# Attention worked in the order of chunks of 512 tokens, its projections done inside the loop of steps instead of ahead of it

## The chip, the core and the metric

One Trainium2 chip, one of its cores. The metric is the device time of one execution in microseconds (us); less is better.

## What is computed

One block over 2,048 tokens of 128 channels: half a mixture-of-experts FFN, attention, half an FFN. Each part reads a layernorm of its input.

```python
x = x + 0.5 * ffn(layernorm(x), ...)      # 8 experts, top 1, 128 -> 512 -> 128
x = x + attn(layernorm(x), ...)           # attn itself returns its input + ...
x = x + 0.5 * ffn(layernorm(x), ...)      # the same weights again
# attn(x): h = 8 heads of d = 16
xn = layernorm(x) * ln_g + ln_b
q, k, v = heads(xn @ Wq.T), heads(xn @ Wk.T), heads(xn @ Wv.T)
q, k = rope(q), rope(k)
attn = softmax(causal(q @ k.T / 4))
qp, kp = q[..., :3] @ head_dirs, k[..., :3] @ head_dirs        # one number per head and token
geo_attn = softmax(causal(qp[:, None] * kp[None, :]))
out = attn @ v + head_scales * (geo_attn @ v - attn @ v)
return x + out @ Wo.T
```

So each head has two causal softmaxes over the same keys, and both need the largest score of each query ahead of the exponential.

## The kernel before

The program is a row of blocks; a block ends when all engines have ended their part of it.

**`ffn` (first)** loads the input and the weights, routes the tokens, gathers their rows by expert, works 23 blocks of 128 rows, and scatters them to DRAM. Then SyncE reads the result back in four loads of four tiles (`k.x_back`). A tile is 128 tokens, a group (`g`) or chunk (`c`) is 512 tokens: four of either.

**`project`** works the front of attention for all 16 tiles. Two layernorms follow each other (L192 statistics, L204 and L213 the normalised rows, both inside `layernorm`), each over all tokens. GpSimd adds the residual (L767). For each group TensorE turns the rows (L831) and projects them to q, k and v with tokens on partitions (L842), ScalarE copies the results out (L804, L805), VectorE and GpSimd apply the rotation (L879, L775, L776, L886), form the dot products with `head_dirs` (L889, L891), and every q and k is split into three bfloat16 parts whose sum is the float32 number (L813, L882, L815, L782). TensorE turns the parts (L857), they are copied out (L820, L898) and stored to DRAM (L758, `parts_dram`). `load_parts` (L679) reads them back so that for each head six products of parts lie below each other: `k.qt` and `k.kt` have 96 rows of products and 3 rows for the shift.

**`lay_out`** waits for `project`. It finds the running maximum of the key dots over all 2,048 tokens (L995 to L1022), writes the rows of the second softmax, turns them (L972) and copies them out to `k.gq` and `k.gk` (L985, L1033), while the last three groups of `load_parts` land.

**`attend`** is a loop of 160 steps. A step is one pair of heads, one chunk of queries and one tile of keys; a unit is all steps of one pair and chunk, of 4, 8, 12 or 16 steps for chunk 0, 1, 2 or 3. The units stand in the order of pairs, and within a pair of chunks:

```python
STEPS = [(pair, c, j) for pair in range(NPAIR) for c in range(NCH) for j in in_order(c)]
```

In a step TensorE makes both kinds of scores for two heads (L1167, L1188, and the causal mask on the diagonal at L1171, L1183), ScalarE takes both exponentials (L1267, two instructions for each step), and TensorE multiplies by v (L1221). After a unit VectorE copies the sums out, TensorE turns them, VectorE divides and mixes (L1321 to L1335).

The largest scores of a unit are found ahead of it in a maximum pass: TensorE makes scores in `max_ps` (L1204), VectorE reduces them (L1301; on the diagonal L1304 and L1307), one such pair being an item. A unit has 8, 16, 24 or 32 items; then `finish_unit` (five small VectorE instructions, L1285 to L1290) and a "turn" item (L1208, L1316) give the shift, which SyncE stores as three rows of `k.qt` (L1275). The items of the first two units (26 with the turn of the first and second) are worked ahead of the first step and use six PSUM banks. The other 310 are handed out over the steps by `spread`: the turn of a unit is due four steps before the unit begins. TensorE and VectorE work them in one order, two banks alternating, and TensorE's program in a step is

```python
main_scores(st + 1)
run_items(step_items[st][:1], counts[st])
values(st - 1)
geo_scores(st + 1)
run_items(step_items[st][1:], counts[st] + 1)
```

Every engine works its own program in order. GpSimd has nothing to do in the loop, SyncE has only the stores of the shift.

**`mix_out`** multiplies by `Wo` and adds to `k.x`; **`ffn` (second)** follows, with the same weights still in SBUF.

Of the kernel before, what the change touches and what calls it, by code (L numbers as in the profile page):

```python
# [42 lines left out]
PRODUCTS = [(0, 0), (1, 1), (2, 0), (0, 1), (1, 0), (0, 2)]  # L43
KQ = len(PRODUCTS) * D
KS = KQ + PARTS
GR = PARTS * PARTS + PARTS
QUAD = 32
HALVES = H * QUAD // P


class Columns:


    def __init__(self, **widths):
        self.at, self.width = {}, 0
        for name, w in widths.items():
# [4 lines left out]
FC = Columns(ident=P, lane=P, blocks=NB, thresholds=NT, rank=E, token=1, tile=NT,  # L61
             cos=NT * D, sin=NT * D)
BC = Columns(ident=P, before=P, ones=P, future=P, future_t=P)


def float_constants():
# [14 lines left out]
    put("tile", np.arange(NT)[None])  # L81
    inverse = np.float32(1.0) / np.float32(10000.0) ** (np.arange(0, D, 2, dtype=np.float32) / np.float32(D))
    angle = np.arange(T, dtype=np.float32)[:, None] * inverse[None].astype(np.float32)
    cos = np.concatenate([np.cos(angle)] * 2, 1).astype(np.float32)
    sin = np.concatenate([-np.sin(angle), np.sin(angle)], 1).astype(np.float32)
    put("cos", cos.reshape(NT, P, D).transpose(1, 0, 2).reshape(P, NT * D))
    put("sin", sin.reshape(NT, P, D).transpose(1, 0, 2).reshape(P, NT * D))
# [3 lines left out]
def bf16_constants(bf16):  # L91

    t = np.zeros((P, BC.width), np.float32)
    q = np.arange(P)[:, None]
    k = np.arange(P)[None]
    for name, a in (("ident", q == k), ("before", q < k), ("ones", np.ones((P, P))),
                    ("future", np.where(k > q, NEG, 0.0)), ("future_t", np.where(q > k, NEG, 0.0))):
        o, w = BC.at[name]
        t[:, o:o + w] = a
    return t.astype(bf16)  # L100
# [29 lines left out]
class Kernel:  # L130


    def __init__(self, nc, ctx, arg):
# [8 lines left out]
        self.w2 = sb("w2", [P, E * F])  # L142
# [5 lines left out]
        self.cf = sb("cf", [P, FC.width])  # L148
        self.cb = sb("cb", [P, BC.width], BF16)

    def c(self, name, a=0, b=None):
        o, w = FC.at[name]
        return self.cf[:, o + a:o + (w if b is None else b)]

# [61 lines left out]
def ffn(k, tag, load, result):  # L216

    nc = k.nc
    with ExitStack() as ctx:
# [13 lines left out]
        routing = route(k, tag, load, sb, sem, banks, routed, rows_dram)  # L233
        running = experts(k, tag, sb, sem, banks, routed, rows_dram, x_dram, result is None)
# [18 lines left out]
        def _(dve):  # L253
            routing.vector(dve)
            running.vector(dve)

        @block.gpsimd
        def _(pool):
            running.gpsimd(pool)
# [22 lines left out]
def route(k, tag, load, sb, sem, banks, routed, rows_dram):  # L282
# [44 lines left out]
    def sync(sp):  # L327
        if load:
            load(sp, loaded)
        norm.wait(sp, NT // 4)  # L330
# [128 lines left out]
def experts(k, tag, sb, sem, banks, routed, rows_dram, x_dram, reload):  # L459
# [75 lines left out]
    def tensor(pe):  # L535
# [16 lines left out]
        def second_layer(b, e):  # L552
# [4 lines left out]
            for f in range(KF):  # L557
                last = nc.tensor.matmul(y_ps[n][:, 0:C], hT[n][:, f, :], k.w2[:, bass.ds(e * F + f * P, P)], start=(f == 0), stop=(f == KF - 1))  # L558
# [8 lines left out]
        pe.wait_ge(routed.digits_ready, 1)  # L567
        for b in range(NB):
# [55 lines left out]
def attention(k):  # L624
# [3 lines left out]
    with ExitStack() as ctx:  # L628
# [4 lines left out]
        k.share = sb("share", [P, H, 2])  # L633
        k.gk = sb("gk", [P, HALVES, T], BF16)
        k.gq = sb("gq", [P, HALVES, T], BF16)
        k.parts_dram = nc.dram_tensor("parts_dram", [2, PARTS, C, T], BF16, kind="Internal").ap()
        k.dots = sb("dots", [P, 2, NT, H])
        k.parts_stored = [ctx.enter_context(nc.semaphore(f"parts_stored{g}")) for g in range(NT // GB)]
        k.laid = [ctx.enter_context(nc.semaphore(f"laid{g}")) for g in range(NT // GB)]
        k.ones_laid = ctx.enter_context(nc.semaphore("ones_laid"))  # L640
        with ExitStack() as inner:
            k.qt = inner.enter_context(nc.sbuf_tensor("qt", [KS, H, T], BF16))
            k.kt = inner.enter_context(nc.sbuf_tensor("kt", [KS, H, T], BF16))

            k.va = inner.enter_context(nc.sbuf_tensor("va", [P, NT, H, 32], F32))
            with ExitStack() as storing:
                n_partsT = 2 * PARTS * GB * P
# [825 lines left out]
```

## Time and profile before

| | us |
|---|---|
| median of 3 runs | 694.58 (693.3 to 695.67) |
| the profiled execution | 691.55 |
| its span, first to last instruction | 689.8 |
| TensorE busy in the span | 536.0 (78%) |
| VectorE busy | 410.1 (59%) |
| ScalarE busy | 392.4 (57%) |
| GpSimd busy | 130.3 (19%) |
| mean granted TensorE clock | 0.885 |

The span runs from the first to the last instruction; the time of the same execution is 1.75 us longer. Busy times are sums over instructions; a busy engine need not be the one that others wait for. A granted clock of 1.00 is 2.4 GHz, 0.50 is 1.2 GHz.

### The profile page before, as it was taken

To read this page: it belongs to the slowest core of one execution; us is meant where nothing else is said; L and a number is where in the kernel's file an instruction comes from. 1 tells how busy PE (TensorE), PEld (TensorE's weight loads), DVE (VectorE), ACT (ScalarE), POOL (GpSimd) and SP (SyncE) were. 2 spreads that over 40 slices of the span, in tenths; PEclk is the share of its full clock that TensorE was granted. 3 is DMA by queue.
4 is the path that set the end of the run, shared out by engine and by line. 5 is a ranking of instruction groups with operands and counts; after the bars stand their busy time and mean duration, and the time that the engine had idled before them with its cause. 6 is when DMAs were issued, how large, how long until landed. Compare 5 with 4: busy or idle time off the path is not lost. (4 is left out here: it accounts for less than half of the span.)

```text
span 689.8 us, 10897 instructions
## 1 busy us (share of the span) xinstructions
PE 536.0 (78%) x3752; PEld 261.5 (38%) x3752; DVE 410.1 (59%) x1263; ACT 392.4 (57%) x648; POOL 130.3 (19%) x121
## 2 busy tenths in 40 slices
PE   3269921563358999999999999999999998535993
PEld 3259921242312332323333233332333122534993
DVE  4646628687685776757666576665666001654662
ACT  2136622443214666787777877788777686313662
POOL 0067742574300000000000000000000000005775
PEclk9999975775657999999999999999999699656997
DMA  8522120016980000000000000000000000021310
GB/s 284 153 40 52 43 90 11 1 46 132 235 137 1 1 1 2 1 1 2 1 1 2 2 1 1 2 2 1 1 2 1 1 1 1 0 63 36 53 50 17
DMA packets 28572, 25.43 MB, mean 37 GB/s; under 512 B 4038, under 2 KB 25967, under 8 KB 28515
## 3 DMA queue, kind: packets, MB, share of 16 engines
q1 hardware_dynamic: 25574, 19.51, 11.6%
q0 software_dynamic: 2944, 5.22, 3.3%
q8 instruction: 31, 0.51, 0.3%
q14 instruction: 23, 0.19, 0.1%
HBM read 17.21 MB, written 8.32 MB: 37 GB/s over the span
## 5 line engine op out<-in xcount | busy, mean ns | idle before, releaser
L1267 ACT ACTIVATE prob_a<-score_ps 128x1024 f32<-128x1024 f32 (+3 forms) x320 | 274.8, 895 | 110.4 <-PE score_ps L1188 72.8
L1301 DVE TENSOR_REDUCE part_max<-max_ps 128x1 f32<-128x512 f32 x186 | 125.1, 689 | 75.1 <-PE max_ps L1204 73.9
L1221 PE MATMUL acc_ps<-prob_a,va 128*32 128x512 f32 (+3 forms) x1280 | 154.4, 555 | 0.1
L1204 PE MATMUL max_ps<-kt,qt 96*128 96x512 bf16 (+3 forms) x304 | 106.1, 362 | 11.3 <-DVE part_max L1301 4.6
L488 POOL DMA_INDIRECT rows_second<-rows_dram_second,gather_index_second x23 | 22.3, 970 | 454.4 <-DVE gather_index_second L442 447.6
L1167 PE MATMUL score_ps<-qt,kt 99*128 99x512 bf16 (+3 forms) x320 | 88.1, 357 | 5.6 <-ACT prob_a L1267 2.8
L1188 PE MATMUL score_ps<-gq,gk 12*128 12x512 bf16 (+3 forms) x320 | 58.2, 361 | 0.2 <-ACT prob_a L1267 0.2
L1304 DVE TENSOR_REDUCE part_max<-max_ps 128x1 f32<-128x128 f32 (+2 forms) x88 | 37.1, 421 | 23.6 <-PE max_ps L1204 23.3
L1204 PEld LDWEIGHTS max_ps<-kt,qt 96*128 96x128 bf16 x304 | 27.9, 97 | 56.6 <-issue 25.9
L1188 PEld LDWEIGHTS score_ps<-gq,gk 12*128 12x128 bf16 x320 | 15.1, 91 | 83.6 <-ACT prob_a L1267 59.4
L1221 PEld LDWEIGHTS acc_ps<-prob_a,va 128*32 128x32 f32 x1280 | 25.4, 109 | 50.2 <-issue 33.7
L1167 PEld LDWEIGHTS score_ps<-qt,kt 99*128 99x128 bf16 x320 | 28.4, 99 | 24.7 <-ACT prob_a L1267 7.2
L1321 DVE COPY acc_rows<-acc_ps 128x512 f32<-128x512 f32 x16 | 11.0, 686 | 40.3 <-PE acc_ps L1221 40.3
L1307 DVE CUSTOM_DVE_ANT_0 masked<-max_ps,cb 128x128 f32<-128x128 f32 x118 | 33.2, 281 | 2.6 <-PE max_ps L1204 2.4
L525 ACT ACTIVATE hT_first<-banks_first,w_of_first 128x128 f32<-128x128 f32 x92 | 26.3, 369 | 13.7 <-PE banks_first L549 13.6
L525 ACT ACTIVATE hT_second<-banks_second,w_of_second 128x128 f32<-128x128 f32 x92 | 26.3, 369 | 13.5 <-PE banks_second L549 13.2
L488 POOL DMA_INDIRECT rows_first<-rows_dram_first,gather_index_first x23 | 22.5, 976 | 44.2 <-DVE gather_index_first L442 37.5
L549 PE MATMUL banks_first<-xn_col_first,w_of_first 128*128 128x128 f32 x184 | 26.1, 287 | 0.0
L549 PE MATMUL banks_second<-xn_col_second,w_of_second 128*128 128x128 f32 x184 | 25.8, 286 | 0.0
L558 PE MATMUL banks_second<-w,hT_second 128*128 x184 | 24.5, 276 | 0.7 <-ACT hT_second L525 0.6
L558 PE MATMUL banks_first<-w,hT_first 128*128 x184 | 24.5, 276 | 0.6 <-ACT hT_first L525 0.6
L500 POOL DMA_INDIRECT out_x<-y_second,scatter_index_second x23 | 22.8, 992 | 7.0 <-issue 6.1
(278 smaller groups left out, 706.2 us busy)
## 6 DMA issues: line engine op xcount, KB each, us to landing
w<-in_W SPq DMA_DIRECT2D x16, 256.0 KB, 5.9
parts_dram<-parts_turned SPq DMA_DIRECT2D x4, 768.0 KB, 7.0
kt<-parts_dram SPq DMA_DIRECT2D x8, 256.0 KB, 10.7
qt<-parts_dram SPq DMA_DIRECT2D x4, 384.0 KB, 11.8
rows_dram_first<-x_rows SPq DMA_DIRECT2D x1, 1056.0 KB, 6.0
rows_dram_second<-x_rows SPq DMA_DIRECT2D x1, 1056.0 KB, 5.7
x_rows<-in_x SPq DMA_DIRECT2D x4, 256.0 KB, 3.7
x_rows<-x_dram_first SPq DMA_DIRECT2D x4, 256.0 KB, 3.8
```

Source lines behind the costliest of these rows:

```text
L488: nc.gpsimd.indirect_dma_start(rows[:, b, :], None, rows_dram, at).then_inc(gathered[b % LANES], 16)
L525: last = nc.scalar.activation(hT[n][:, f, :], hid_ps[n][:, f, :], ACT.Silu, bias=w1[b % W1_AHEAD][:, F + f:F + f + 1])
L549: last = nc.tensor.matmul(hid_ps[n][:, f, :], w1[b % W1_AHEAD][:, f * P:(f + 1) * P], xnT[n][:], start=True, stop=True)
L558: last = nc.tensor.matmul(y_ps[n][:, 0:C], hT[n][:, f, :], k.w2[:, bass.ds(e * F + f * P, P)], start=(f == 0), stop=(f == KF - 1))
L1167: last = nc.tensor.matmul(score_ps[:, MAIN, hd, off:], k.kt[:, pair * 2 + hd, j * P:(j + 1) * P], k.qt[:, pair * 2 + hd, q], start=True, s ...
L1188: last = nc.tensor.matmul(score_ps[:, GEO, hd, off:], k.gk[own, h // 4, j * P:(j + 1) * P], k.gq[own, h // 4, q], start=not diagonal(st), ...
L1204: nc.tensor.matmul(m[:, 0:width], k.qt[0:KQ, h, q0:q0 + P], k.kt[0:KQ, h, w * CH:w * CH + width], start=True, stop=True).then_inc(item_rea ...
L1221: last = nc.tensor.matmul(acc_ps[c % 2][o:o + 32, off:], k.va[:, j, pair * 2 + hd, :], prob[:, st % SLOTS, kind, hd, off:], start=(st in B ...
L1267: nc.scalar.activation(prob[:, st % SLOTS, kind, :, off:], score_ps[:, kind, :, off:], ACT.Exp).then_inc(exp_done, 1)
L1301: v.tensor_reduce(row[:, DIAGONAL - c + w:DIAGONAL - c + w + 1], m[:], AX.X, ALU.max).then_inc(item_out, 1)
L1304: v.tensor_reduce(row[:, DIAGONAL + 1:DIAGONAL + 2], m[:, 0:i * P], AX.X, ALU.max)
L1307: v.tensor_tensor_reduce(masked[n % 2][:], m[:, i * P:(i + 1) * P], k.cbf("future"), 1.0, -3e38, ALU.add, ALU.max, row[:, DIAGONAL:DIAGONA ...
```

## The change

`project` and `lay_out` are removed. Their work is the front of a group, and `attend` does it group by group.

- The steps run by chunk, and within a chunk by pair, so that chunk 0 of all pairs comes first and needs only the first 512 tokens.
- The front of a group has items of its own in the two banks of the maximum pass: `x` (turn the normalised rows), `q`, `k` (projected with channels on partitions, float32, 512 columns), `v`, `dots`, and four `select` items (bfloat16 matmuls that put the parts of the dots into the rows of `k.gq` and `k.gk`). VectorE or ScalarE takes each one out (`by_scalar`).
- Front 0 and most of front 1 stand ahead of the first step, the rest of front 1 in steps 0 to 7, front 2 in steps 19 to 30, front 3 in steps 55 to 66 (`FRONT_BEGINS`). Of the maximum pass 18 items stand ahead of the loop, 318 in it.
- The two layernorms become one: the second one's variance is worked out from the first one's moments, in three sets (group 0, group 1, groups 2 and 3).
- The rotation has channels on partitions: three VectorE instructions for q and three for k, and an add on GpSimd. The tables of cosine and sine, 128 x 2,048 each, are loaded by group. The parts go straight from SBUF to `k.qt` and `k.kt` in 12 loads a group (`lay`), with no store to DRAM; one set of buffers serves all groups.
- In the loop ScalarE copies at the end of a step (`front`), and GpSimd works adds, subtractions, the normalised rows of groups 2 and 3 and the residual (`grow`).
- A diagonal item is one VectorE instruction over its whole width in place of two, except the first of four, which was one before.
- `w2` is no longer kept: each `ffn` loads it (8 loads of 256 KB). Small weights of attention are loaded at the start, scaled and reordered at the end of the first `ffn` (`arrange_weights`), where GpSimd also clears the padding of `k.va` at the start.

The core of the diff:

```diff
-STEPS = [(pair, c, j) for pair in range(NPAIR) for c in range(NCH) for j in in_order(c)]
-UNITS = [(pair, c) for pair in range(NPAIR) for c in range(NCH)]
+STEPS = [(pair, c, j) for c in range(NCH) for pair in range(NPAIR) for j in in_order(c)]
+UNITS = [(pair, c) for c in range(NCH) for pair in range(NPAIR)]
...
+LAID = 2 * 16 * len(PRODUCTS)
+FRONT_BEGINS = {1: -5, 2: 18, 3: 54}
+
+def front_items(g):
+
+    at = {1: ("x", g), 2: ("q", g), 3: ("k", g), 4: ("v", g), 5: ("dots", g)}
+    for half in range(HALVES):
+        for m in range(2):
+            at[9 + 2 * half + m] = ("select", g, m, half)
+    return at
...
+    begin = [("x", 0), ("q", 0), ("k", 0), ("v", 0), ("x", 1), ("dots", 0), ("q", 1), ("k", 1), ("v", 1)] + selects(0) + plan([0, 1])
+    steps = spread(plan(list(range(2, len(UNITS)))))
+    for g, begins in FRONT_BEGINS.items():
+        for at, item in front_items(g).items():
+            if begins + at >= 0:
+                steps[begins + at] = steps[begins + at] + [item]
...
+            def run_item(n):
+
+                item, m = ITEMS[n], bank(n)
+                if n >= 2:
+                    wait_out(pe, ITEMS[n - 2][:5])
+                kind = item[0]
+                if kind == "scores":
+                    _, u, hd, i, w = item[:5]
+                    pair, c = UNITS[u]
+                    if not pair and not hd and not i and not w:
+                        pe.wait_ge(laid[c], LAID)
...
+                elif kind in ("q", "k"):
+                    wait_out(pe, ("x", item[1]))
+                    last = nc.tensor.matmul(m, k.wqk[:, kind == "k", :], xnT[:], start=True, stop=True)
...
+                elif kind == "dots":
+                    for s in range(2):
+                        pe.wait_ge(added, 2 * item[1] + s + 1)
+                        last = nc.tensor.matmul(m[0:DOT_ROWS], k.dirs_of[:, s, :], roped[s][0:3 * H], start=(s == 0), stop=(s == 1))
...
+            def front(g, at):
+                if at == 1:
+                    columns_out(g)
+                if at == 4:
+                    v_out(g)
+                    first_part(g, 0)
+                if at == 5:
+                    first_part(g, 1)
+                    dots_out(g)
+                if at == 6:
+                    second_part(g, 0)
+                if at == 7:
+                    second_part(g, 1)
+                    dot_first(g)
+                if at == 8:
+                    dot_second(g)
+                if at in (9, 11):
+                    queries_out(g, (at - 9) // 2)
...
+                for kind in range(2):
+                    act.wait_ge(scores_ready, 2 * st + kind + 1)
+                    s.activation(prob[st % SLOTS][:, kind, :, off:], score_ps[:, kind, :, off:], ACT.Exp).then_inc(exp_done, 1)
+                for g, at in fronts(st):
+                    front(g, at)
...
+            for g in range(1, NG):
+                if g > 1:
+                    normalise(g)
+                for m in range(2):
+                    add(g, m)
+                for m in range(2):
+                    first_rest(g, m)
+                for m in range(2):
+                    last_part(g, m)
+                dot_first_rest(g)
+                dot_last_part(g)
+                grow(g)
...
+            def lay(g):
+
+                for m, to in enumerate((k.qt, k.kt)):
+                    sp.wait_ge(part2, 2 * g + m + 1)
+                    for j, product in enumerate(PRODUCTS):
+                        sp.dma_start(to[j * D:(j + 1) * D, :, of_group(g)], parts[m][:, product[m]]).then_inc(laid[g], 16)
...
+            load_tables(0)
+            sp.dma_start(k.kt[KQ:KS].rearrange("a h t -> a (h t)"), k.arg["ones_rows"]).then_inc(ones_laid, 16)
+            load_tables(1)
+            lay(0)
+            load_tables(2)
+            store_shift(0)
+            store_shift(1)
+            lay(1)
...
+            def rope(g, m, scores):
...
+                v.tensor_tensor(roped[m][:], scores, cos, ALU.mult)
+                v.tensor_tensor(rest[m][0:half], scores[half:P], sin[half:P], ALU.mult)
+                v.tensor_tensor(rest[m][half:P], scores[0:half], sin[0:half], ALU.mult).then_inc(out_by_vector, 1)
...
+        for e in range(E):
+            to = w2[:, e * F:(e + 1) * F].rearrange("p (f c) -> p f c", f=KF)
+            sp.dma_start(to, k.arg["W2"][e].rearrange("(f p) c -> p f c", p=P)).then_inc(w2_loaded, 16)
         norm.wait(sp, NT // 4)
```

## Rows read from the trace of the kernel before

**Rows 1.** The span in 40 equal slices, TensorE's busy tenths and granted clock.

```profile
PE   3269921563358999999999999999999998535993
PEclk9999975775657999999999999999999699656997
```

**Rows 2.** Busy by stage: start:end length, PE, PEld, DVE, ACT, POOL (instructions), clock, DMA share, GB/s.

```profile
101.00:116.60 15.60, 0.00 (x0) 0.00 (x0) 14.14 (x86) 4.17 (x10) 4.50 (x1) 0.50 0.22 56
116.60:168.60 52.00, 29.14 (x144) 18.58 (x144) 38.17 (x47) 24.12 (x51) 25.99 (x20) 0.70 0.18 45
168.60:193.00 24.40, 7.16 (x69) 5.78 (x69) 15.58 (x33) 6.25 (x7) 9.20 (x4) 0.64 1.13 224
193.00:207.10 14.10, 8.98 (x25) 2.71 (x26) 13.48 (x60) 1.49 (x2) 0.00 (x0) 0.50 0.73 120
207.10:580.80 373.70, 362.32 (x2547) 112.82 (x2547) 218.10 (x656) 274.83 (x320) 0.00 (x0) 0.97 0.01 1
```

**Rows 3.** Busy by unit of the loop, columns as in rows 2; ScalarE works two a step.

```profile
208.30:221.90 13.60, 11.82 (x61) 3.79 (x58) 7.00 (x18) 5.52 (x8) 0.00 (x0) 0.68 0.01 2
221.90:245.70 23.80, 21.56 (x154) 7.10 (x154) 18.28 (x52) 14.74 (x17) 0.00 (x0) 1.00 0.00 1
245.70:277.60 31.90, 29.73 (x202) 9.41 (x200) 23.09 (x81) 21.52 (x24) 0.00 (x0) 1.00 0.01 2
...
315.10:323.80 8.70, 8.70 (x73) 3.36 (x72) 6.03 (x17) 5.51 (x9) 0.00 (x0) 1.00 0.01 2
323.80:341.30 17.50, 17.50 (x133) 6.01 (x132) 11.43 (x29) 13.27 (x17) 0.00 (x0) 1.00 0.00 1
341.30:366.20 24.90, 24.51 (x184) 7.71 (x184) 15.94 (x62) 20.04 (x24) 0.00 (x0) 1.00 0.01 2
366.20:402.00 35.80, 35.63 (x250) 10.61 (x248) 21.70 (x63) 28.70 (x32) 0.00 (x0) 1.00 0.00 1
...
545.20:580.80 35.60, 33.96 (x227) 7.87 (x226) 1.84 (x5) 28.69 (x33) 0.00 (x0) 0.91 0.00 1
```

**Rows 4.** Groups of instructions from 101 to 207.1 us: busy, mean ns of one, idle before.

```profile
L842 PE MATMUL qkv_ps<-wqkv,xnT_a 128*128 128x384 f32 x16 | 10.0, 782 | 7.6 <-ACT va L805 5.8 <-ACT xnT_a L794 1.8
...
L782 POOL TENSOR_TENSOR gk<-project_memory,gk 128x1024 bf16<-128x1024 f32 x2 | 4.2, 2124 | 6.3 <-ACT gk L815 6.3
...
L831 PE MATMUL xnT_a_ps<-cf,va 128*128 128x128 f32 x16 | 3.7, 381 | 25.1 <-DVE va L204 25.1
...
L813 ACT CAST gk<-project_memory 128x1024 bf16<-128x1024 f32 x2 | 2.1, 1046 | 2.2 <-DVE project_memory L890 2.2
...
L794 ACT ACTIVATE xnT_a<-xnT_a_ps,ln_shift,gain 128x512 f32<-128x512 f32 x2 | 1.6, 780 | 0.4 <-PE xnT_a_ps L831 0.4
```

**Rows 5.** Timeline: start, duration, engine, line; one VectorE operation alone and beside GpSimd.

```profile
130.36 0.76 DVE L889 TENSOR_TENSOR project_memory<-project_memory,dirs 128x192 f32<-128x192 f32 x1
...
137.11 2.13 POOL L782 TENSOR_TENSOR gk<-project_memory,gk 128x1024 bf16<-128x1024 f32 x1 [3.14 <-ACT gk L815]
137.12 2.33 DVE L889 TENSOR_TENSOR project_memory<-project_memory,dirs 128x192 f32<-128x192 f32 x1
```

**Rows 6.** VectorE's groups of instructions in the loop, columns as in rows 4.

```profile
L1301 DVE TENSOR_REDUCE part_max<-max_ps 128x1 f32<-128x512 f32 x184 | 123.7, 689 | 75.1 <-PE max_ps L1204 73.9
L1307 DVE CUSTOM_DVE_ANT_0 masked<-max_ps,cb 128x128 f32<-128x128 f32 x112 | 31.5, 281 | 2.4 <-PE max_ps L1204 2.3
```

**Rows 7.** Loads of key rows: issue in ns, landing in us; then a load on an idle queue.

```profile
L679 SPq DMA_DIRECT2D kt<-parts_dram x16: 589/606/1445, 164.5 to 191.8; - x16
...
DMA to landing us min/median/max: 7.1/11.1/12.5
...
x_rows<-x_dram_first SPq DMA_DIRECT2D x4, 256.0 KB, 3.8
```

**Rows 8.** SyncE's queue: the loads of w2 at the start, the second row store.

```profile
10.22 8.12 SPq L1434 DMA_DIRECT2D w<-in_W  x8
...
611.74 0.39 SPq L332 DMA_DIRECT2D rows_dram_second<-x_rows  x1
```

More of the change, by code:

```diff
@@ L653, in attention @@
             attend(k)
         mix_out(k)
-def runs(parts):
-    out = []
-    for j, a in enumerate(parts):
-        if out and a == out[-1][1] + out[-1][2]:
-            out[-1][2] += 1
-        else:
-            out.append([j, a, 1])
-    return out
-Q_RUNS, K_RUNS = (runs([product[w] for product in PRODUCTS]) for w in range(2))
-LAID = 16 * (len(Q_RUNS) + len(K_RUNS))
-def load_parts(k, sp, g):
-    tokens = slice(g * GB * P, (g + 1) * GB * P)
-    sp.wait_ge(k.parts_stored[g], 16)
-    for w, to, places in ((0, k.qt, Q_RUNS), (1, k.kt, K_RUNS)):
-        for j, a, n in places:
-            src = k.parts_dram[w, a:a + n, :, tokens].rearrange("a (d h) t -> (a d) h t", h=H)
-            sp.dma_start(to[j * D:(j + n) * D, :, tokens], src).then_inc(k.laid[g], 16)
@@ L1070, in spread @@
 def spread(items):
-    due, n = [], 0
-    for n, item in enumerate(items):
-        if item[0] == "turn":
-            due.append((BEGINS[item[1]] - 4, n + 1))
+    due = [(BEGINS[item[1]] - 4, n + 1) for n, item in enumerate(items) if item[0] == "turn"]
     out, done = [], 0
@@ L1150, in diagonal, with of_group, fronts @@
             return j >= 4 * c
+        def of_group(g):
+            return slice(g * CH, (g + 1) * CH)
+        def fronts(st):
+            return [(g, st - begins) for g, begins in FRONT_BEGINS.items()]
         STORED = 16 * 2
@@ new lines, in first_part, with second_part, dots_out @@
+            def first_part(g, m):
+                act.wait_ge(added, 2 * g + m + 1)
+                if g:
+                    act.wait_ge(laid[g - 1], LAID)
+                s.copy(parts[m][:, 0], roped[m][:]).then_inc(part0, 1)
+            def second_part(g, m):
+                act.wait_ge(rest1, 2 * g + m + 1)
+                s.copy(parts[m][:, 1], rest[m][:]).then_inc(part1, 1)
+            def dots_out(g):
+                wait_ready(act, ("dots", g))
+                if g:
+                    act.wait_ge(dot_part2, g)
+                s.copy(dots[0:DOT_ROWS], bank(NUMBER["dots", g])[0:DOT_ROWS]).then_inc(out_by_scalar, 1)
@@ new lines, in _ @@
+            roots(0, slice(0, GB))
+            normalise(0, (2, 3))
+            columns_out(0)
+            roots(1, slice(GB, 2 * GB))
+            normalise(1, range(GB))
+            v_out(0)
+            first_part(0, 0)
+            first_part(0, 1)
+            columns_out(1)
+            second_part(0, 0)
+            second_part(0, 1)
+            dots_out(0)
+            roots(2, slice(2 * GB, NT))
+            dot_first(0)
+            v_out(1)
+            dot_second(0)
+            for half in range(HALVES):
+                queries_out(0, half)
```

802 lines of the change are left out of this document (369 added, 433 removed).

## The prediction

> **What bounds the kernel now.** I read the page's slices first [rows 1]. There are three stretches of dense TensorE work: the two FFNs at the ends and, from about 215 us on, the loop of attention. Between the first FFN and the loop lies a stretch in which TensorE is rarely full and its clock is mostly granted at half.
>
> The busy times by stage say what that stretch is [rows 2]. From 101.0 us, when the first rows are back, to 116.6 TensorE does nothing: two layernorms over all tokens keep VectorE busy for 14.14 of 15.6 us. Then 52.0 us of projection, rotation and splitting by VectorE (38.17), GpSimd (25.99) and TensorE (29.14), in turns. Then 24.4 us in which the loads set the pace (DMA share 1.13, 224 GB/s). Then 14.1 us of maximum pass with VectorE full. Together 106.1 us before the first score of the loop, for all 2,048 tokens, though the first unit needs 512.
>
> The loop takes 373.7 us with TensorE busy for 362.32 at a clock of 0.97: TensorE is its limit. The units show how that depends on items [rows 3]. From the lists in the code, with 2 items a step a unit takes 8.7, 17.5, 24.9 and 35.8 us for chunks 0 to 3 (2.17 to 2.24 us a step) at a busy TensorE. Where the schedule hands out more, it is longer: 25 items in the second unit instead of 16 cost 23.8 instead of 17.5 us, 36 in the third instead of 24 cost 31.9 instead of 24.9. That is 0.70 and 0.58 us for an item beyond two a step, near the 0.69 us that VectorE takes for one [rows 6]. The first unit, 16 items in 4 steps and a clock of 0.68, takes 13.6 us, 3.4 a step.
>
> **Part 1, ahead of the loop.** I follow group 0 from 101.0 us. The clock was 0.50 there [rows 2], so TensorE is costed at half rate.
>
> - Statistics and normalised rows of four tiles, a quarter of the work of one layernorm whose two take 15.6 us, but with the same dozen short dependent instructions: 4.3 us, to 105.3.
> - Turn the rows: half rate, four at 0.27 = 1.1; copy out 0.78 [rows 4]: to 107.3.
> - q: a 384-column float32 product takes 1.46 at half rate (a pair of the 782 ns rows with the overlap between them taken off), so 512 columns 1.9: 109.3. VectorE rotates q in three instructions of about 0.69 = 2.1, then k: 111.4 and 113.5. GpSimd's 1,024 columns take 2.12 [rows 4], so the add of k takes 1.06: 114.7.
> - VectorE then does the moments of groups 2 and 3 (2.6), the first rests (1.3); ScalarE splits at 0.6 for 512 columns (1.05 for 1,024 [rows 4]); GpSimd makes the last parts: q at 118.5, k at 119.6.
> - SyncE issues 12 loads at 0.61 [rows 7], on which it is 126.5. Their landing is the unknown. The loads of before took 7.1 to 12.5 us, behind megabytes of other loads; 256 KB on an idle queue took 3.8 [rows 7]. Here one group's 1.5 MB at 224 GB/s is 7 us, the same as its issue, so no backlog builds up and I take 4: laid at 130.5.
> - Beside it runs the chain of the dots: product, scan, three splits, front 1's q and k on VectorE between them, four selects: about 130. The scan over 512 columns isn't in the trace; between one reduce (0.69) and 2.1 I take 1.4. Neither chain covers the other by more than a microsecond.
> - Sixteen items with two banks at about 0.7, two finishing runs of 1.1, two turns of 0.5: 14.4; first scores 1.0. VectorE's order (rotations of group 1 between splits), and GpSimd reading beside it, I put at 1.
>
> First exponential at 147 against 208.3: **minus 61**.
>
> **Part 2, the loop's own work.** The same 160 steps, 318 items instead of 310, but placed otherwise: counting `spread`, 51 items in the 16 steps of chunk 0, 86 in the 32 of chunk 1, 96 in the 48 of chunk 2, 85 in the 64 of chunk 3. From the units of rows 3: chunk 0 at 2.7 us a step, which VectorE sets (3.2 narrow items at 0.6, mixing and finishing 0.8): 45 with its cold start. Chunk 1: 70 plus 22 surplus items at 0.6: 83. Chunk 2: 4 x 25 = 100. Chunk 3: 3 x 35.7 and a last one of 33.5 to 35.6 without items: 141. Sum 369, against 373 or less: **minus 3**. The saved VectorE instructions (a diagonal of width 512 is one of 0.69 instead of 0.55 and 0.28) are in the 0.6.
>
> **Part 3, fronts in the loop.** One full front costs TensorE 0.6 (turns) + 0.9 + 0.9 (q, k) + 1.0 (v) + 1.7 (dots) + 1.0 (selects) = 6.1 us at full rate; ScalarE eleven copies, about 6.8; VectorE six rotation instructions, two copies, scan and bound, 7.8; GpSimd about 12. In the loop ScalarE is busy 275 of 374 and VectorE 218 of 374, so their sums fit, but four times in a front (x, v, dots, select) ScalarE's next exponential stands behind a copy that waits for TensorE's item of the same step. TensorE then lacks the next scores for about 1 us. Front 3 lies where TensorE is the limit: 6.1 + 4 = 10. Front 2 lies at 3 items a step, where VectorE is: 7.8 + 4 = 12. The rest of front 1: 5. Sum **plus 27**.
>
> **Part 4, waits for `laid`.** The first items of chunk 1 stand in step 4, of chunk 2 in step 27, of chunk 3 in step 72. The second part of k is cut by ScalarE at the end of step 2 (front 1) and step 25 (front 2). After it come GpSimd (1.1 and a wait), six issues (3.7) and a landing (about 3.5): 8.5 us after the end of the step. TensorE is there after one more step, 2.6 to 3.2 us. Behind its waiting item stand the values, the geometric scores and every later item, so all engines run dry: 7 us in step 4, 6 us in step 27, none in step 72 (9 steps of room). **Plus 13**. The store of the shift of unit 2 queues behind these loads, but is due four steps later.
>
> **Part 5, at nothing.** The reload of `w2` in the second FFN: 8 issues take 8.12 [rows 8] from about 592.7 in that profile, the row store came at 611.7 [rows 8], so 11 us of room; the norm hides it, and if not, it costs up to 8. In the first FFN the queue ends some 3 us later, about a microsecond ahead of its store. `arrange_weights` lies behind the last scatter.
>
> Sum: 691.55 - 61 - 3 + 27 + 13 = 667.5 for an execution like the profiled one; the median of the runs is 3.03 above it, so **670**.
>
> **Rivals.**
>
> 1. *The fronts vanish in the slack.* VectorE and ScalarE idle a quarter to two fifths of the loop; if the loads land early and only TensorE's work is added, the loop gains 15 us and no waits: 694.6 - 64 + 15 = 645.6. Against it: TensorE's unit rows have no gaps to hide in.
> 2. *VectorE waits for GpSimd.* A product of 192 columns takes 0.76 us alone and 2.33 beside a GpSimd subtraction that starts 10 ns earlier [rows 5], so it waited for its end. In the loop GpSimd now reads SBUF for 12 of a front's 31 us; some 20 short VectorE instructions of finishing and mixing can meet it, at half of 1.06 each, and the finishing chain delays a turn: 7 us more, 677.6. The Trainium skill ("SBUF — State Buffer", section "Who interferes with whom") says that a VectorE instruction with two SBUF inputs, or in a two-port mode, and a GpSimd instruction that reads SBUF exclude each other for their whole length. By that rule the reductions from PSUM are safe and only those short ones are hit; the trace's 2.33 agrees.
> 3. *Loads from SBUF to 16 partitions land as late as before,* at 11 us and not 4 [rows 7]: 7 or 8 us more in each of three places, 692.
> 4. *Slower than before: TensorE stays at half clock through chunks 0 and 1.* The place is steps 0 to 47, where VectorE sets the pace and TensorE stops for `laid`. A step of the cold first unit took 3.4 us, one at full rate with as many items would be 2.65: 0.75 a step. Over 48 steps 36 us: 706. It decides from 32 cold steps on. Against it: in the second unit, with TensorE busy 21.56 of 23.8 us, the clock was 1.00 [rows 3].
>
> **How the numbers follow.** My forecast 0.57, rival 1 0.18, rival 2 0.12, rival 3 0.08, rival 4 0.05. The unknown sizes around the forecast (landing 2 to 7 us, the scan, 10 us either way for the fronts) reach from 652 to 685. The range that leaves out rival 4, half of rival 3 and the far end of rival 1 is **645 to 690**. A measurement of this kernel can tell 0.3% (2 us) from no change: faster 0.92, the same 0.02, slower 0.06.
>
> **What would show it.** The first exponential near 147 us; `laid` as what ended TensorE's longest waits, at steps 4 and 27 (some 7 us each); a loop of 400 to 410 us; units of chunks 2 and 3 without a front at 25 and 35.7 us; gaps of about 1 us at `dots` and `x` items; the stretch after the loop unchanged at 109 us. I am wrong if the first exponential comes after 160 us, if the loop is under 390 or over 420, or if the clock row shows half rate through chunk 1.

## The result: slower by 2.6%, and the profile after

The changed kernel takes 713.41 us (median of 4 runs, 708.62 to 716.96), the kernel before 694.99 us beside it (4 runs, 693.3 to 695.67): ratio 1.0264, 95% interval 1.0201 to 1.0328. The forecast was 670 us with a range of 645 to 690. The profiled execution took 713.51 us with a span of 711.7.

The page's slices of the changed kernel, TensorE's busy tenths and its granted clock, answer to [rows 1]:

```profile
PE   3269916577888786999888899999999998544993
PEclk9999966555998666699977999999999999755998
```

The dense stretch of the loop begins earlier than before, at the ninth slice, but for fifteen slices the busy row shows mostly sevens and eights, and the clock row falls three times, to 5, to 6 and to 7. Before, the loop's slices show nines in both rows from the fourteenth slice on. (Some executions of any of these kernels are slower, at a lower granted clock: medians and ranges below include them, ratios leave them out, and as the profiled executions of kernels 4, 5 and 6 were such ones, only waits are read from them.)

Busy time by stage (start:end and length, TensorE, weight loads, VectorE, ScalarE, GpSimd with instructions, clock, DMA share, GB/s), then three units of the loop, columns alike; they answer to [rows 2, 3]:

```profile
0.00:147.00 147.00, 83.99 (x522) 66.36 (x522) 89.75 (x324) 53.91 (x154) 60.77 (x63) 0.84 0.42 100
147.00:600.50 453.50, 412.10 (x2595) 123.77 (x2596) 239.64 (x602) 288.18 (x350) 40.46 (x41) 0.88 0.10 13
600.50:711.70 111.20, 70.58 (x525) 65.47 (x521) 56.82 (x195) 42.87 (x134) 45.70 (x46) 0.77 0.22 53
```

```profile
147.05:167.70 20.65, 17.25 (x69) 4.95 (x71) 8.48 (x33) 8.39 (x15) 4.61 (x4) 0.50 0.40 51
167.70:186.00 18.30, 13.87 (x87) 4.63 (x82) 9.03 (x30) 6.40 (x11) 7.39 (x9) 0.68 0.29 31
245.50:288.20 42.70, 32.90 (x135) 8.46 (x136) 18.89 (x47) 16.84 (x23) 10.99 (x12) 0.62 0.32 38
```

The first exponential starts at 147.05 us, where the forecast had it. Nearly the whole miss lies in the loop: 453.5 us where about 409 were forecast (369 for its own work, 27 for the fronts, 13 for `laid`) and where it took 372 before. The stretch behind it is 111.2 us against 109.0. The unit from 245.5 us on, which holds most of front 2, takes 42.7 us with TensorE busy for 32.9 of them, at a clock of 0.62.

What ended ScalarE's waits between 147 and 400 us, where the fronts lie (line waited for, total us, times, longest):

```profile
ACT gq L1077 <- PE max_ps L976: 25.6, 6, 6.5
ACT dots L1063 <- PE max_ps L972: 19.6, 3, 7.8
...
ACT va L1047 <- PE max_ps L968: 11.7, 2, 7.0
ACT dot_parts L1069 <- DVE dots L1285: 9.1, 3, 4.2
ACT xnT_a L1042 <- PE max_ps L962: 6.0, 2, 3.5
```

And TensorE's, over the same stretch:

```profile
PE score_ps L910 <- ACT prob_a L1124: 22.7, 16, 2.2
...
PE max_ps L949 <- DMA kt<-parts: 2.7, 2, 1.6
```

ScalarE stands 72 us at copies and splits of the fronts, in 16 places (a split of 0.7 us not counted), 62.9 of them for products of TensorE, and TensorE in turn stands 22.7 us in 16 places for its exponentials. One of them, at the dots of front 3, in the timeline (start, duration, engine, line; in brackets the idle time before it and its releaser):

```profile
370.53 3.64 PE L972 MATMUL max_ps<-roped,dirs_of 24*48 24x512 f32 x4
...
374.21 0.58 ACT L1063 COPY dots<-max_ps 48x512 f32<-48x512 f32 x1 [6.30 <-PE max_ps L972]
374.69 1.92 ACT L1124 ACTIVATE prob_a<-score_ps 128x1024 f32<-128x1024 f32 x2
...
375.76 1.03 PE L910 MATMUL score_ps<-qt,kt 99*128 99x512 bf16 x2 [1.59 <-ACT prob_a L1124]
```

The item is the last thing that TensorE does in its step. ScalarE has come to its copy 6.3 us earlier and waits through the whole step; only then come the next two exponentials, and TensorE has nothing to do until the first of them frees a score bank. The two matmuls that follow take 1.03 us together; in a stretch of full clock such a pair takes 0.60 (shown below). So the wait is seen twice: in the gap, and in what runs after it at the lower clock.

### The profile page after: what moved, and what is told of

The parts are those of the page before. It is cut to its first block and busy times, and to the rows that moved or that the text cites. A ratio compares the mean times of both kernels' runs of the same rounds, so it can differ in the third digit from the quotient of the medians.

```text
span 711.7 us, 10668 instructions
## 1 busy us (share of the span) xinstructions
PE 566.7 (80%) x3635; PEld 255.6 (36%) x3635; DVE 386.2 (54%) x1121; ACT 385.0 (54%) x636; POOL 146.9 (21%) x150
## 5 line engine op out<-in xcount | busy, mean ns | idle before, releaser
L1323 DVE TENSOR_REDUCE part_max<-max_ps 128x1 f32<-128x512 f32 x192 | 130.4, 689 | 97.8 <-PE max_ps L949 95.9
L989 PE MATMUL acc_ps<-prob_a,va 128*32 128x512 f32 (+3 forms) x1280 | 163.1, 583 | 0.1
L949 PE MATMUL max_ps<-kt,qt 96*128 96x512 bf16 (+2 forms) x320 | 118.5, 389 | 15.4 <-DVE part_max L1329 5.7
L910 PE MATMUL score_ps<-qt,kt 99*128 99x512 bf16 (+3 forms) x320 | 92.9, 374 | 24.7 <-ACT prob_a L1124 24.3
L1329 DVE CUSTOM_DVE_ANT_0 masked<-max_ps,cb 128x128 f32<-128x128 f32 (+3 forms) x128 | 61.3, 486 | 63.4 <-PE max_ps L949 63.1
L931 PE MATMUL score_ps<-gq,gk 15*128 15x512 bf16 (+3 forms) x320 | 60.3, 373 | 0.2 <-ACT prob_a L1124 0.2
L931 PEld LDWEIGHTS score_ps<-gq,gk 15*128 15x128 bf16 x320 | 15.2, 92 | 89.1 <-ACT prob_a L1124 59.0
L1150 POOL TENSOR_TENSOR roped<-roped,rest 128x512 f32<-128x512 f32 x8 | 10.5, 1314 | 168.1 <-DVE rest L1307 168.1
L564 ACT ACTIVATE hT_first<-banks_first,w_of_first 128x128 f32<-128x128 f32 x92 | 26.3, 369 | 13.7 <-PE banks_first L588 13.6
L597 PE MATMUL banks_second<-w_second,hT_second 128*128 x184 | 25.1, 281 | 0.7 <-ACT hT_second L564 0.7
L597 PE MATMUL banks_first<-w_first,hT_first 128*128 x184 | 24.5, 276 | 0.6 <-ACT hT_first L564 0.6
```

Of the source, the lines that this page charges most:

```text
L564: last = nc.scalar.activation(hT[n][:, f, :], hid_ps[n][:, f, :], ACT.Silu, bias=w1[b % W1_AHEAD][:, F + f:F + f + 1])
L597: last = nc.tensor.matmul(y_ps[n][:, 0:C], hT[n][:, f, :], w2[:, bass.ds(e * F + f * P, P)], start=(f == 0), stop=(f == KF - 1))
L910: last = nc.tensor.matmul(score_ps[:, MAIN, hd, off:], k.kt[:, pair * 2 + hd, j * P:(j + 1) * P], k.qt[:, pair * 2 + hd, q], start=True, s ...
L931: last = nc.tensor.matmul(score_ps[:, GEO, hd, off:], k.gk[own, h // 4, j * P:(j + 1) * P], k.gq[own, h // 4, q], start=not diagonal(st), ...
L949: last = nc.tensor.matmul(m[:, 0:width], k.qt[0:KQ, h, q0:q0 + P], k.kt[0:KQ, h, w * CH:w * CH + width], start=True, stop=True)
L989: last = nc.tensor.matmul(acc_ps[UNIT_OF[st] % 2][o:o + 32, off:], k.va[:, j, pair * 2 + hd, :], prob[st % SLOTS][:, kind, hd, off:], star ...
```

## Experiments

Kernel 1 is the kernel of experiment 1, and so on.

**Theory A**: ScalarE, which works in program order, stands at front copies whose product TensorE computes at the end of the same step; TensorE then starves, and its clock falls. **Rivals**: the order by chunk alone keeps the clock low (rival 4 of the prediction); the fronts' work is simply too much for the loop wherever it stands. The kernel before ran at 693.75 us (13 runs) beside the first four runs, at 690.26 (7 runs) beside the next three and at 693.28 (7 runs) beside the last three.

**1. The item first in its step.** TensorE computes the front's product ahead of the step's maximum items, and with it ahead of the values and the geometric scores, which stand between the first item of a step and the rest:

```diff
-                steps[begins + at] = steps[begins + at] + [item]
+                steps[begins + at] = [item] + steps[begins + at]
```

> The front's item of a step stands first in the step's list instead of last; nothing else changes. Theory A (ScalarE's order: an exponential stands behind a copy that waits for TensorE's last item of the same step, and TensorE then waits for that exponential): ScalarE's 72.7 us of waits ahead of its front copies fall below 25, the loop goes from 456 to about 425 us, the whole from 713 to about 685. Theory B (the clock: in the steps of chunks 0 and 1 TensorE is too little busy whatever the order, and half rate costs the time): the same within 5 us. Theory C (waits for the loads of the key rows): the same, or slower, as the items come to their waits sooner.

Measured: 674.3 us (669.26 to 675.37, 4 runs), ratio 0.9706 (0.965 to 0.9762). One line that moves a product inside its step turns 2.6% slower into 2.9% faster. ScalarE's waits in this kernel, and its loop as a whole:

```profile
ACT dot_parts L1069 <- DVE dots L1285: 10.1, 3, 4.0
ACT dots L1063 <- PE max_ps L972: 6.4, 3, 3.3
ACT gq L1077 <- PE max_ps L976: 6.3, 6, 1.4
ACT va L1047 <- PE max_ps L968: 4.1, 2, 2.3
ACT xnT_a L1042 <- PE max_ps L962: 1.7, 2, 1.0
```

```profile
147.00:562.70 415.70, 391.82 (x2601) 121.80 (x2599) 238.07 (x602) 289.63 (x350) 40.22 (x41) 0.94 0.11 14
```

The four waits for TensorE fall from 62.9 to 18.5 us. The time fell by more than I expected (about 685, the loop about 425). At the dots of front 3 the stay of 6.30 us is one of 1.20, and the product takes 1.91 us instead of 3.64:

```profile
334.13 1.91 PE L972 MATMUL max_ps<-roped,dirs_of 24*48 24x512 f32 x4
336.08 0.58 ACT L1063 COPY dots<-max_ps 48x512 f32<-48x512 f32 x1 [1.20 <-PE max_ps L972]
```

The loop is 37.8 us shorter. TensorE does the same matmuls in both, yet only 17.5 us of the difference are time in which it stood (41.4 against 23.9); 20.3 are busy time (412.1 against 391.8), at a clock of 0.94 instead of 0.88.

**2. All fronts ahead of the loop, the order by chunk kept.** `FRONT_BEGINS = {}`; the items, splits and loads of fronts 1 to 3 are worked through before the first score.

> All of fronts 1, 2 and 3 is worked ahead of the first step, one group after the other; the steps still run by chunk. Theory A: with no copies in it the loop takes 370 to 380 us as it did before the change (456 now); the first exponential comes near 200 us instead of 147; the whole about 686. Theory B: the order of chunks alone keeps the clock at half in chunks 0 and 1, the loop takes over 395 us and the whole over 705.

Measured: 694.87 us (689.94 to 696.13, 10 runs), ratio 1.0005 (0.9978 to 1.0031). Its loop as a whole, and a pair of matmuls in it:

```profile
212.40:580.10 367.70, 356.06 (x2546) 112.17 (x2546) 217.41 (x575) 274.33 (x320) 0.00 (x0) 0.99 0.01 1
```

```profile
278.32 0.60 PE L913 MATMUL score_ps<-qt,kt 99*128 99x512 bf16 x2
```

The loop by itself, in the new order, takes 367.7 us at a clock of 0.99; the order is not what lowers the clock. The first exponential comes at 212.4 us, later than I expected (about 200), so this version wins nothing: the rest of front 1 and fronts 2 and 3 cost 65.4 us ahead of the loop (212.4 - 147.0). Inside it they cost 85.8 in the changed kernel and 48.0 with the item first (453.5 and 415.7 less 367.7). The second row is a pair of matmuls at full clock, 0.60 us, the one that took 1.03 above.

This kernel also gives the yardstick for the loop of the changed kernel. 453.5 - 367.7 = 85.8 us: TensorE busy 56.0 more (412.1 against 356.1), standing 29.8 more (41.4 against 11.6).

**3. VectorE takes the products out.** The order of TensorE stays as in the changed kernel, items last; in the loop x, v, dots and the selected queries (x and v of fronts 2 and 3, dots and queries of 1 to 3) are copied out by VectorE, which meets the banks in the items' order.

```diff
-                if at == 1:
-                    columns_out(g)
                 if at == 4:
-                    v_out(g)
                     first_part(g, 0)
                 if at == 5:
                     first_part(g, 1)
-                    dots_out(g)
...
-                if at in (9, 11):
-                    queries_out(g, (at - 9) // 2)
...
+                elif kind == "dots":
+                    dve.wait_ge(dot_part2, item[1])
+                    v.tensor_copy(dots[0:DOT_ROWS], m[0:DOT_ROWS]).then_inc(out_by_vector, 1)
```

> In the loop VectorE takes out the x, v, dots and all select items of the fronts instead of ScalarE; ScalarE keeps the splits of q, k and the dots. Theory A: no exponential stands behind a wait for TensorE's item, the loop falls to about 420 us, the whole to about 680. Theory B: 705 or more. Theory D (VectorE against GpSimd): slower than now, as VectorE gets 0.6 us more of each of ten copies.

Measured: 673.39 us (670.87 to 679.2, 4 runs), ratio 0.9733 (0.9667 to 0.98). What is left of ScalarE's waits at fronts:

```profile
ACT dot_parts L1069 <- DVE dots L1279: 8.8, 3, 4.0
ACT parts L1053 <- POOL roped L1144: 3.1, 4, 1.7
```

Here nothing on TensorE changed place and no work was saved, the copies only changed engine: the same products come last in the same steps, but the engine that waits for them is not the one that feeds the scores. TensorE stands 4.3 us for exponentials between 147 and 400 us, against 22.7. That is the cleanest evidence for theory A.

**4. Both together.**

> Both of the edits of the first and third run. Theory A: little beyond the better of the two alone (about 675), since either takes the same wait away; waits of TensorE for the loads of key rows, 2.7 us now, grow to 5 to 15. Theory B: 705 or more.

Measured: 683.34 us (674.83 to 686.09, 4 runs), ratio 0.9817 (0.9743 to 0.9891). No better than either alone (the three intervals overlap, so that it is worse is not shown either), and against what I expected. The waits for loads that I expected to grow are not there in its trace, and of ScalarE's stays those for the largest dot are left, 10.3 us, and 0.7 us more. I have no cause for the missing gain; this stays open.

**5 to 7. The splits of the dots one step later.** ScalarE's `dot_first` at offset 7 waits for the largest dot, for which VectorE works its scan; the step lasted 6.9 us in the kernels above as well. One offset later VectorE is done:

```diff
-            at[9 + 2 * half + m] = ("select", g, m, half)
+            at[10 + 2 * half + m] = ("select", g, m, half)
...
-                    dot_first(g)
                 if at == 8:
+                    dot_first(g)
+                if at == 9:
                     dot_second(g)
```

With the item first:

> The item first in its step, as in the run that took 674.3 us, and the splits of the dots one step later (first part at offset 8, second at 9, the selecting products at 10 to 13). Theory A (the loss is ScalarE, in program order, standing at products and splits that the same step has only just begun): the three stays of ScalarE for VectorE's largest dot, 10.1 us together in that run, go, the step at offset 7 falls from 6.9 us to about 4.5 in each of fronts 1, 2 and 3; 664 us, 660 to 669. Rival (what is left is TensorE's clock and the added work alone, ScalarE's stay at the dots lies beside products that are late anyway): 672 to 676.

Alone, items last as in the changed kernel:

> The changed kernel as it is, items last, with only the splits of the dots one step later. Theory A: the 9.1 us of ScalarE's stays for the largest dot go and the 64 us behind TensorE's items remain: 704 us, 698 to 709, the clock still near 0.86. Rival: with one wait less TensorE's clock holds longer and more than the wait comes back, under 696; or nothing is won, 711 to 716.

With VectorE taking the products out:

> VectorE takes out the products in the loop, as in the run that took 673.4 us, and the splits of the dots come one step later. Theory A: the 8.8 us of stays go: 664 us, 660 to 669. Rival: VectorE, which now takes the items out, sets the largest dot later too, so that the stay comes back at offset 8: 671 to 675.

Measured: 668.64 us, ratio 0.9651 (0.9563 to 0.974); 717.38 us, ratio 1.0262 (1.0149 to 1.0376); 672.95 us, ratio 0.9657 (0.9548 to 0.9767). The stay of ScalarE goes in each. In the first:

```profile
ACT gq L1077 <- PE max_ps L976: 10.9, 6, 4.9
...
ACT dot_parts L1069 <- DVE dots L1286: 1.6, 2, 0.9
```

and in the second, items last:

```profile
ACT gq L1077 <- PE max_ps L976: 25.5, 4, 7.7
ACT dots L1063 <- PE max_ps L972: 17.7, 3, 6.3
...
ACT dot_parts L1069 <- DVE dots L1286: 0.9, 1, 0.9
```

Yet the time hardly follows. In the first and third the ratio is lower than without the shift by 0.0055 and 0.0076, some 4 to 5 us where the stay at this place fell by 8.5 (10.1 to 1.6) and 7.9 us (8.8 to 0.9), and the intervals overlap, so even that isn't shown. In the first the trace shows where waiting came back: ScalarE's stays at the selected queries grew from 6.3 to 10.9 us, and TensorE's waits for the loads of key rows from 0.5 to 4.3. In the second nothing was won: 1.0262 against 1.0264. A stay of 3 us was taken away in steps where the longer ones, of up to 7.7 us, remained; that these are the reason is argued, not shown. I expected about 9 us in all three. The first median lies in its range, beside a kernel before that took 690.26 us. The second is a miss. The third lies where the rival had it (671 to 675), but not for the rival's reason: the stay did not come back.

**8 and 9. Standing alone, without fronts.** How much of the loss is the clock? In kernel 2, whose loop has no fronts and runs at 0.99, ScalarE is kept away from its exponentials by 92 copies of a tile that nobody reads, in lumps where the stays of fronts 2 and 3 lay, or spread over the same steps:

```diff
+            copies = {1: 5, 4: 10, 5: 11, 7: 5, 9: 8, 11: 7}
...
+                for _ in range(copies.get(st - 18, 0) + copies.get(st - 54, 0)):
+                    s.copy(rest[0][:], roped[0][:]).then_inc(stalled, 1)
+                    stalls += 1
+                    act.wait_ge(stalled, stalls)
```

For the second `copies` holds 3 or 4 at each of the offsets 1 to 14.

> The kernel with all fronts ahead of the loop (694.9 us; its loop 367.7 us, TensorE busy 356 of them at a granted clock of 0.99), and in the loop, at the steps where fronts 2 and 3 lay in the changed kernel, nothing but ScalarE kept away from its exponentials: copies of a 128x512 tile that nobody reads, one behind the other, 5, 10, 11, 5, 8 and 7 of them at offsets 1, 4, 5, 7, 9 and 11 behind the steps 18 and 54. By the 0.62 us of a copy and something for its end that is 28 to 35 us for each front, 57 to 70 together, near the 50.6 us of stays and 13 us of operations of ScalarE in those steps of the changed kernel. Theory A (standing of ScalarE alone makes the loss, its length less what the steps absorb, and TensorE's clock falls because of it): the loop grows by 45 to 60 us, of which TensorE's busy time by 8 to 20 though it does the same matmuls, the granted clock of the loop falls below 0.96; total 740 to 755. Rival (the clock fell for another reason than the standing, the front's own products): busy time stays within 3 us of 356 and the clock at 0.99; total 735 to 745.

> The same 92 copies, spread evenly: 3 or 4 (2.0 to 2.8 us) in each of the 14 steps behind steps 18 and 54. Theory A with the clock following how long TensorE stands in one stretch: the steps get longer by nearly the copies, 50 to 60 us in all, but TensorE's busy time grows less than in the run with the copies in lumps. Rival: the clock follows how little TensorE does over a stretch of steps, lumps or not, and its busy time grows as much or more.

Measured: 760.95 us (752.49 to 764.24, 4 runs; the quicker two took 752.49 and 757.95), against 693.28 before, and 738.28 us (734.21 to 739.37, 4 runs), ratio 1.0653 (1.0587 to 1.0719). The loop of the one, then of the other:

```profile
212.50:647.20 434.70, 393.73 (x2541) 116.80 (x2540) 219.16 (x575) 329.58 (x412) 0.00 (x0) 0.87 0.00 1
```

```profile
211.00:624.20 413.20, 379.64 (x2542) 113.79 (x2540) 219.32 (x575) 327.76 (x412) 0.00 (x0) 0.93 0.00 1
```

TensorE has the same matmuls as in kernel 2 (2,546 recorded there, 2,541 here). In lumps it stands 29.4 us more (41.0 against 11.6) and is busy 37.7 us more (393.7 against 356.1). Spread, it stands 22.0 us more and is busy 23.6 us more. So 59 us of copies lengthen the loop by 67.0 us in lumps and by 45.5 us spread. The rival, that the clock fell for the fronts' own products, is out: here are none. The expectation of 45 to 60 us for the lumps was too low, because I had put the growth of busy time at 8 to 20; that for the spread copies (50 to 60) was too high. Busy time grew less when the copies were spread, as theory A had it, but TensorE also stood less, so that the length of a single gap matters is only in part shown: 1.28 us of busy time for each us of standing in lumps, 1.07 spread, one trace each. How it comes about, in slices of 4 us of the kernel with lumps:

```profile
277.00:281.00 4.00, 0.37 (x2) 0.10 (x1) 1.05 (x5) 3.78 (x8) 0.00 (x0) 0.65 0.00 0
281.00:285.00 4.00, 2.88 (x13) 0.42 (x13) 0.21 (x1) 3.84 (x8) 0.00 (x0) 0.50 0.00 0
...
293.00:297.00 4.00, 4.00 (x15) 0.74 (x13) 1.98 (x6) 3.38 (x5) 0.00 (x0) 0.50 0.00 0
297.00:301.00 4.00, 3.80 (x17) 0.98 (x17) 1.72 (x4) 3.37 (x5) 0.00 (x0) 0.50 0.00 0
301.00:305.00 4.00, 4.00 (x29) 1.25 (x21) 2.00 (x7) 2.31 (x4) 0.00 (x0) 0.87 0.00 0
```

TensorE stands 3.6 of 4 us while ScalarE works the ten copies, and its clock falls in that slice to the lower level (0.50, that is 1.2 GHz). It stays there in all slices up to 301 us, also in the last two, in which TensorE is busy for 4.00 and 3.80 us; 15 and 17 matmuls fit into these, and 29 into the next, in which the clock is back. Its gap of 4.75 us there is ended by the exponential, and the pair behind it takes 1.01 us:

```profile
282.12 1.01 PE L914 MATMUL score_ps<-qt,kt 99*128 99x512 bf16 x2 [4.75 <-ACT prob_a L1136]
```

**10. Items first, splits later, and VectorE takes out the selected queries only.**

> The items first and the splits of the dots one step later, and VectorE takes out the selected queries in the loop, for which ScalarE still stood 10.9 us. Theory A: 4 to 8 us less than that kernel's 668.6 on its chip, 0.955 to 0.96 of the kernel before. Rival: VectorE gets late with its maxima instead, as it did where it took out everything, and the ratio stays at 0.965 or rises.

Measured: 678.87 us (673.05 to 679.11, 4 runs), ratio 0.9765 (0.9691 to 0.984). Not better than kernel 5. The rival's number holds, its mechanism does not show: between 147 and 400 us TensorE waits 10.5 us for VectorE's maxima, and 11.2 in kernel 5. What the trace does show is one long wait of TensorE for the loads of front 2 (kernel 1 has none there):

```profile
251.39 1.01 PE L949 MATMUL max_ps<-kt,qt 96*128 96x512 bf16 x2 [3.86 <-DMA kt<-parts]
```

And it shows that equal standing does not cost the same. Chunk 1 of kernel 3, then of kernel 10, with 10.1 and 10.3 us of standing:

```profile
206.80:306.30 99.50, 89.42 (x576) 30.01 (x575) 69.76 (x180) 57.75 (x70) 15.59 (x16) 0.93 0.15 22
202.30:310.80 108.50, 98.23 (x579) 30.56 (x581) 70.03 (x176) 59.06 (x74) 15.72 (x16) 0.83 0.15 21
```

The matmuls are the same within 3 records, and the chunk is 9.0 us longer, nearly all of it busy time at a lower clock. Together with run 4 it says that taking the last stays off ScalarE by loading VectorE was not seen to win anything when the item is already first. Kernels 1, 3, 5 and 7 beat the kernel before by 2% or more, at 0.965 to 0.973 of it; their intervals overlap and I can't rank them. Kernels 4 and 10 are faster too, but for them 2% is not clear.

## Why the prediction was wrong

**Part 1, ahead of the loop: right in its sum.** 147.05 us measured for 147 forecast. Up to the loads the steps held too: in the timeline the twelve are issued from 119.14 to 126.96 us (forecast: done at 126.5).

```profile
119.14 3.90 SPq L1201 DMA_DIRECT2D qt<-parts  x6
123.09 3.87 SPq L1201 DMA_DIRECT2D kt<-parts  x6
...
134.20 0.48 PE L949 MATMUL max_ps<-kt,qt 96*128 96x128 bf16 x2 [2.61 <-DMA kt<-parts]
```

But the first item came at 134.2 instead of 130.5 us, since the last load landed 7.2 us after its issue and not 4; and from there to the exponential it took 12.9 us instead of 16.5. Two sizes were off by 3.7 us each and cancelled; that the sum came out to 0.05 us is luck. The landings by the page's table of issues (KB each, median us to landing):

```profile
qt<-parts SPq DMA_DIRECT2D x24, 128.0 KB, 4.4
kt<-parts SPq DMA_DIRECT2D x24, 128.0 KB, 6.9
```

**Part 2, the loop's own work: right in its sum.** 367.7 us in kernel 2 for 369 forecast; by chunk 42.6, 81.6, 106.1 and 137.4 for 45, 83, 100 and 141, so chunk 2 was 6 us too low and the others together 7 too high.

**Part 3, the fronts in the loop: the step that failed.** It named the wait (an exponential behind a copy that waits for TensorE), said that "TensorE then lacks the next scores for about 1 us" four times in a front, and priced nothing behind that: the matmuls that follow were costed at full clock. The loop came out at 453.5 us, over the 420 that the prediction itself had set as a sign of being wrong. By kernel 2 as yardstick the fronts and the waits for `laid` cost 85.8 us where Parts 3 and 4 had 27 + 13 = 40. Taken apart:

- TensorE's own work for the items. Two whole fronts at 6.1 us, and the dots and selects of front 1 at 2.7, are 15 us by the forecast. Chunk 2 holds all of front 3, and kernels 2 and 3 both work it at a clock of 1.00 (rows below): 112.8 - 105.5 = 7.3 us for a front. At that rate, an estimate, the items take 18 us: 3 more than forecast.
- TensorE standing: 29.8 us. The forecast had 40 - 15 = 25, in part under other names. It stood for ScalarE 16 times, 1.4 us on average, not some ten times 1; ScalarE's stays beyond the four places of the forecast are at the second take-out of queries and at the split that waits for the scan. So the sum of the gaps was nearly right.
- TensorE slower: 56.0 - 18 = 38 us, against nothing in the forecast. This is the missing term, and most of the 44.5 us by which the loop missed: I priced a gap at its length. Kernel 8 measures it by itself: 29.4 us of added standing bring 37.7 us of busy time for the same matmuls.

```profile
336.60:442.70 106.10, 105.53 (x757) 32.56 (x760) 66.80 (x166) 83.62 (x97) 0.00 (x0) 1.00 0.01 1
```

```profile
306.30:424.20 117.90, 112.78 (x781) 35.62 (x784) 77.95 (x181) 87.65 (x102) 12.51 (x12) 1.00 0.12 15
```

I also had read the cover wrongly. ScalarE's copy waits not for "TensorE's item of the same step" in the sense of its own microsecond, but for everything that TensorE does ahead of that item in the step, since the item is the last: 6.3 us at the dots of front 3, up to 7.8. Kernel 1, in which the item is first, ends slightly above the forecast: 674.3 us against 670, and a loop of 415.7 against 409.

**Part 4, waits for `laid`: sized wrongly.** 13 us forecast; TensorE waited 2.7 us in two places, 1.6 the longest. Front 2 in the timeline:

```profile
255.23 0.61 ACT L1057 CAST parts<-rest 128x512 bf16<-128x512 f32 x1
...
257.74 3.85 SPq L1201 DMA_DIRECT2D kt<-parts  x6
...
258.90 0.62 ACT L1069 CAST dot_parts<-dots 32x512 bf16<-32x512 f32 x1 [3.05 <-DVE dots L1285]
...
268.81 0.59 PE L949 MATMUL max_ps<-kt,qt 96*128 96x512 bf16 x2 [1.59 <-DMA kt<-parts]
```

From k's split to the item it is 13.6 us, and the landing, 7.2 us behind the last issue at 261.6, was slower than the 3.5 I took. But TensorE came to the item only 12 us behind the split, where I had it there after one step of 2.6 to 3.2: ScalarE's stay of 3.05 us for the scan and steps at half clock lay between. The delay that Part 3 missed covered the one that Part 4 forecast. Kernels 5 and 10 bear this out: with the stay for the scan gone from the step ahead, TensorE does wait for these loads, 3.8 and 3.9 us.

**Part 5, at nothing.** The stretch behind the loop is 111.2 us against 109.0 before, with TensorE's busy time 70.6 against 68.1 at the same clock of 0.77; the cause of these 2 us is open. In kernel 2, which has the same reload of `w2`, it is 108.9 (689.0 - 580.1), so the reload costs nothing that can be seen.

**The rivals.** Rival 4 named the right symptom, a low clock in chunks 0 and 1 and 706 us, at a chance of 0.05. The clock was 0.73 and 0.77 in them, half only in parts. Its cause was wrong (VectorE sets the pace there): kernel 2 has the same order and the same maximum pass on VectorE, and 0.91 and 1.00 in these chunks. The argument against it, that the second unit of the kernel before ran at 1.00, was a row of a loop without such waits and said nothing of one with them. Rival 1, no waits and 645.6 us, is out. Rival 2 was small: the four short VectorE instructions that split the shift, 14 of each in the loop, take 10.4 us in the changed kernel and 9.6 in kernel 2. Rival 3's landing of 11 us did not come: 6.9 us for `kt`, more than I took, and it cost little for the reason under Part 4.

The row that rival 2 took for a VectorE product alone, 0.76 us, was not alone: it began in the middle of a GpSimd product. Without one beside it the same product takes 0.37 us, and both longer ones end 0.2 us after GpSimd's instruction. So the waiting is plainer in the trace than the prediction read it:

```profile
129.56 1.36 POOL L775 TENSOR_TENSOR project_memory<-qk,cf 128x256 f32<-128x256 f32 x1 [0.49 <-ACT va L805]
...
149.57 0.37 DVE L889 TENSOR_TENSOR project_memory<-project_memory,dirs 128x192 f32<-128x192 f32 x1
```

## What to carry to other kernels

When work is placed in a loop, ask of every engine that takes a result out: where in the producer's order of that step does the result stand, and what of its own does this engine hold up meanwhile? Put the producer first in the step, or give the copy to an engine that nobody waits for. And where TensorE is the bound, price its added standing at somewhat more than twice its length. That is an estimate from this kernel alone: 29.8 us of standing came with about 38 more of busy time, 29.4 with 37.7, 22.0 with 23.6, and kernels 3 and 10 show that equal standing need not cost the same.

## What the runs showed of the hardware that I had not expected

- The clock's part of a stall is larger than the stall: 37.7 us of busy time behind 29.4 us of standing in lumps, 23.6 behind 22.0 spread. The same copies in shorter pieces are cheaper, but not free.
- No long gap is needed. In the changed kernel TensorE's longest wait between 147 and 400 us is 2.2 us, and the mean granted clock of that stretch is 0.78, against 0.91 and 1.00 in chunks 0 and 1 of the loop without fronts.
- The granted clock stayed at 0.50 through two slices of 4 us with TensorE busy for 4.00 and 3.80 of them, and came back in the next (0.87, with 29 matmuls instead of 15).
- Ahead of the loop two fronts and the rest of a third cost 65.4 us, with TensorE busy for 30.7 of them at a clock of 0.55; inside it, with the item first, the same work costs 48.0. A loop with TensorE at its limit was still the better place.
